# Gated cross-attention block: rows of ones by engine copies, a written-out opening, three loads on ScalarE's DMA queue

## The chip, the cores and the metric

One core of one Trainium2 chip. The metric is device time in microseconds (us) of one execution of the program; lower is better. Engines are called PE (TensorE), ACT (ScalarE), DVE (VectorE), POOL (GpSimd) and SP (SyncE, which here only issues transfers).

## What is computed

For each of 16 batches, x has 112 rows of 256, ctx has 375 keys of 256, and there are 16 heads of 16:

```python
q = layernorm(x) @ Wq.T + bq ; k = v = ctx @ Wq.T + bq
scores = where(mask == 0, -1e9, q k^T / 4) ; p = softmax(scores) ; a = (p v) @ Wo.T + bo
x1 = x + tanh(g_xattn) * a
l = layernorm(x1) ; q_l = round(l / (amax_row(l) / 127)) ; q_r = round(rhs / (amax_col(rhs) / 127))
out = x1 + tanh(g_ffn) * (q_l @ q_r) * scale_l * scale_r
```

All inputs are float32, the mask int32 (its values here are all ones). The FFN is an int8 product that is done exactly in bf16.

## The kernel before

Each engine has its own instruction list, written out by hand. Order between engines is kept by semaphores alone, so an instruction that waits holds up everything behind it on its engine.

The work is laid out in periods t = -3 to 17 of 12 units u. In period t, PE does the transposed scores of batch t (`scores_t`, into `st_ps`, two banks), ACT their exponentials (`exp`), PE the products with v (`pv`); beside that the plain scores of batch t + 1 (`row_scores`, three banks `rows_ps`), whose masked row maxima DVE takes (`max_of_row`, 256 in all), and "jobs" for other batches from the table `JOBS`: the two halves of the key projection of batch t + 3 (`k0`, `k1`), transposes of x normalised (`xt`) and the query projection (`qp`) of t + 3, value transposes (`v0` to `v2`) of t + 2, the transposes of the maxima (`m0`, `m1`), the output side of batch t - 1 and the FFN of batch t - 2. A unit of PE is: the row scores of its heads (`ROW_HEADS` says how many), one group of transposed scores, its jobs, and every third unit the products with v. Jobs alternate between two PSUM banks, so a job waits until the job two before it has been read out. Periods -3 and -2 only run jobs (`FIRST_JOBS`, `JOBS`), period -1 also takes the row scores of batch 0.

Keys and queries are split into three bf16 parts (high, mid, low): ACT reads the projection out of PSUM (`k_copy`, `q_copy`) and casts the high part (`k_high`), POOL subtracts (`k_rest_of`, `q_rest_of`), DVE casts the mid part (`k_mid`, `q_mid`), POOL makes the low part (`k_low`, `q_low_of`). SP then copies the parts into `k_stack` and `q_stack` (`fill_stack`, 6 copies for each of k and q in a batch). In these stacks 96 rows are the terms of the product; three more rows of `k_stack` are ones and the matching rows of `q_stack` are minus the row maximum in three parts, so that `scores_t` comes out with the maximum already taken off. The maxima get there by `split_max` (POOL), `m0`/`m1` (PE), `max_copy` (ACT) and `max_rows` (SP).

In the kernel before, the three rows of ones are written by three transfers from `ones_bf` (L311) after the constants are ready. SP issues everything: first Wq, ctx 0, bq, x 0, the FFN weight, ctx 1, the masks of batches 0 to 3, both gates and bo (L299 to L308), then the ones, then the stacks. The other masks and Wo are issued by SP in periods -1 and 0. ACT's second block of the opening is `gate()` (L647), which waits for the gates and bo and stands ahead of every `q_copy`. The FFN weight is quantised by DVE in period -3 (`ffn_weight`), transposed by the job `rt` in period -2, and its scales are spread by the job `sc` in period -2 (read by `ffn_scale_row`). At the far end, DVE takes the statistics of the last batch (`spread_of_x1`, `centre`, `quant_scale_last`) in units 10 and 11 of period 16, behind `ffn_scale` of batch 14 in unit 7.

## Time and profile before

| | us |
|---|---|
| median of 3 runs (lowest to highest) | 303.02 (302.57 to 304.13) |
| the profiled execution, its own time | 304.17 |
| span of its trace, first to last instruction | 302.4 |
| PE busy in the span | 273.1 (90%) |
| DVE, ACT, POOL busy | 229.3, 181.2, 175.3 |

The profile is one execution: every instruction with its start, its length and what it waited for. Times in it count from the start of the span. PE's granted clock is shown as a share of full speed. A busy PE is not PE at its peak, since matmuls are pipelined; idle time of an engine matters only where another waits for it.

### The profile page before, as it was taken

The page shows a single profiled execution, that of the slowest core. Times are in us where ns is not written, and L with a number is a line of the kernel's source. Part 1 is how long each engine was busy: PE and PEld are TensorE (multiplying, and loading weights), DVE is VectorE, ACT ScalarE, POOL GpSimd, SP SyncE. Part 2 cuts the span into 40 slices and gives each one's busy share as a digit, 9 for nine tenths or more (in the row PEclk, how much of TensorE's full clock was granted, in tenths as well). Part 3 has the DMA queues.
Part 4 walks back from the last instruction along what each step waited for, and adds up shares of the span by engine and source line. Part 5 has one row for each costly group of instructions (what it writes and reads, how often), then busy time and mean ns, then how long its engine had stood idle before and what let it go on. Part 6 is the DMA issues. An engine that isn't in the chain of part 4 may idle for free.

```text
span 302.4 us, 9683 instructions
## 1 busy us (share of the span) xinstructions
PE 273.1 (90%) x3269; PEld 194.9 (64%) x3269; DVE 229.3 (76%) x796; ACT 181.2 (60%) x452; POOL 175.3 (58%) x424
## 2 busy tenths in 40 slices
PE   8459769999999999999999999999999999998841
PEld 7236446766767676767777776777676767766520
DVE  1624947686888888898979797889787988986443
ACT  1344256654767676767676766767676767666510
POOL 3344655452768676676757575757675857544220
PEclk9956999999999999999999999999999999999975
DMA  7965794973463546455455445545546334400101
GB/s 217 126 126 157 193 230 126 264 188 87 105 183 105 156 125 172 118 127 153 111 166 132 131 126 142 141 122 147 144 113 173 104 106 106 134 1 3 34 0 33
DMA packets 37969, 38.74 MB, mean 128 GB/s; under 512 B 17712, under 2 KB 35488, under 8 KB 37920
## 3 DMA queue, kind: packets, MB, share of 16 engines
q1 hardware_dynamic: 37920, 38.12, 48.8%
q8 instruction: 27, 0.44, 0.6%
q14 instruction: 22, 0.18, 0.2%
HBM read 11.57 MB, written 1.84 MB: 44 GB/s over the span
## 4 chain that ended last, share of the span: by engine, by line
PE 61%; DVE 9%; DMA 8%; issue 8%; POOL 5%; ACT 5%; SPq 4%; POOLq 0%; ACTq 0%; DVEq 0%
PE job_ps L358 21%; PE o_ps L358 11%; PE st_ps L358 11%; PE rows_ps L358 10%; DMA q_stack<-m_t 4%; DVE masked_scores L718 4%; DMA bo_row<-bo_in 4%; PE job_ps L371 4%; SPq L279 2%; ACT p_t L564 2%; PE job_ps L399 2%; ACT k_part L579 2%; PE job_ps L420 1%; DVE q_low L826 1%; PE job_ps L406 1%
## 5 line engine op out<-in xcount | busy, mean ns | idle before, releaser
L718 DVE CUSTOM_DVE_ANT_0 masked_scores<-rows_ps,penalty 112x375 bf16<-112x375 f32 x256 | 131.3, 544 | 32.0 <-PE rows_ps L358 31.4
L564 ACT ACTIVATE p_t<-st_ps 128x448 f32<-128x448 f32 (+1 forms) x192 | 103.6, 542 | 40.0 <-PE st_ps L358 39.5
L358 PE MATMUL rows_ps<-k_stack,q_stack 96*112 96x375 bf16 x256 | 76.3, 338 | 1.7 <-DVE row_max L718 1.3
L358 PEld LDWEIGHTS st_ps<-q_stack,k_stack 99*128 99x128 bf16 x768 | 55.5, 99 | 28.7 <-ACT p_t L564 6.7
L358 PE MATMUL st_ps<-q_stack,k_stack 99*128 99x112 bf16 x768 | 69.4, 212 | 3.8 <-DMA q_stack<-m_t 1.8
L358 PE MATMUL job_ps<-ctx_sb,wq_sb 128*128 128x375 f32 x128 | 50.9, 523 | 0.2 <-DVE scale_row L884 0.2
L358 PE MATMUL o_ps<-p_t,v_ones 128*17 128x112 f32 (+1 forms) x1536 | 50.2, 261 | 0.1
L358 PEld LDWEIGHTS rows_ps<-k_stack,q_stack 96*112 96x112 bf16 x256 | 29.0, 128 | 20.1 <-issue 8.6
L358 PEld LDWEIGHTS o_ps<-p_t,v_ones 128*17 128x17 f32 (+1 forms) x1536 | 33.4, 97 | 11.7 <-issue 6.6
L960 POOL TENSOR_TENSOR k_part<-k_rest,k_part 128x375 bf16<-128x375 f32 x32 | 28.6, 894 | 20.5 <-DVE k_part L727 16.6
L572 ACT ACTIVATE k<-job_ps,bq_sb 128x375 f32<-128x375 f32 x32 | 18.4, 575 | 32.6 <-PE job_ps L358 32.5
L952 POOL TENSOR_TENSOR k_rest<-k,k_part 128x375 f32<-128x375 f32 x32 | 28.0, 874 | 6.6 <-ACT k_part L579 6.2
L358 PEld LDWEIGHTS job_ps<-ctx_sb,wq_sb 128*128 128x128 f32 x128 | 23.5, 203 | 10.4 <-issue 2.0
L371 PE MATMUL job_ps<-ident,k 128*128 128x128 f32 (+1 forms) x96 | 20.7, 300 | 5.6 <-ACT q L606 5.6
L1010 POOL TENSOR_SCALAR var<-mv 112x1 f32<-112x1 f32 x16 | 3.2, 202 | 36.7 <-DVE mv L799 36.7
L718 DVE DVE_READ_ACCUMULATOR2_ANT row_max<- 112x1 f32 x256 | 21.0, 82 | 0.0
L588 ACT COPY v_ones<-job_ps 128x256 f32<-128x256 f32 (+1 forms) x48 | 17.6, 367 | 2.9 <-PE job_ps L371 2.3
L358 PE MATMUL job_ps<-y_t,wq_sb 128*128 128x112 f32 x128 | 17.9, 284 | 1.3 <-ACT y_t L597 1.3
L358 PE MATMUL job_ps<-wo_sb,attn_t 128*112 128x256 f32 x64 | 17.2, 392 | 0.5 <-ACT attn_t L632 0.5
L358 PEld LDWEIGHTS job_ps<-y_t,wq_sb 128*128 128x128 f32 x128 | 16.1, 196 | 2.1 <-ACT k L572 1.5
L371 PEld LDWEIGHTS job_ps<-ident,k 128*128 128x128 f32 (+1 forms) x96 | 11.9, 161 | 7.6 <-ACT q L606 5.8
L579 ACT CAST k_part<-k 128x375 bf16<-128x375 f32 x32 | 16.3, 510 | 0.5
(98 smaller groups left out, 388.2 us busy)
## 6 DMA issues: line engine op xcount, KB each, us to landing
k_stack<-k_part SPq DMA_DIRECT2D x96, 192.0 KB, 3.0
ctx_sb<-ctx_t_in SPq DMA_DIRECT2D x16, 375.0 KB, 3.5
q_stack<-q_part SPq DMA_DIRECT2D x96, 56.0 KB, 2.4
mask_sb<-mask_in SPq DMA_DIRECT2D x4, 656.2 KB, 7.4
x_sb<-x_in SPq DMA_DIRECT2D x8, 224.0 KB, 3.6
out_dram<-final SPq DMA_DIRECT2D x7, 224.0 KB, 2.8
q_stack<-m_t SPq DMA_DIRECT2D x32, 5.2 KB
wq_sb<-wq_t_in SPq DMA_DIRECT2D x1, 256.0 KB, 2.6
```

What stands on the lines that cost most here:

```text
L279: sp.dma_start(dst[i:TERMS:len(parts), b % NB4, :, :, :].rearrange("d h a n -> d (h a n)"), src[:, b % 2, part, :, :].rearrange("p a n -> ...
L358: return nc.tensor.matmul(out_, lhs_t, rhs, start=start, stop=stop, skip_group_check=True)
L371: ins = nc.tensor.transpose(job_bank(f"v{c}", b)[0:CHUNK[c], a * P:(a + 1) * P], k32[:, b % 2, a, c * P:c * P + CHUNK[c]], ident[:, :])
L399: ins = nc.tensor.transpose(job_bank("ot", b)[0:S, g * P:(g + 1) * P], o_t[:, g * S:(g + 1) * S], ident[:, :])
L564: nc.scalar.activation(p_t[0:CHUNK[c], n % NP_, :], st_ps[n % NT][0:CHUNK[c], 0:G * S], ACT.Exp).then_inc(s_p, 1)
L572: nc.scalar.activation(k32[:, b % 2, a, :], job_bank(f"k{a}", b)[:, 0:KEYS], ACT.Identity, bias=bq_sb[:, a:a + 1]).then_inc(s_read[f"k{a}" ...
L579: nc.scalar.copy(k_part[:, b % 2, HI, a, 0:KEYS], k32[:, b % 2, a, :]).then_inc(s_khi, 1)
L588: nc.scalar.copy(v_ones[0:n, b % 4, c, :, 0:DK].rearrange("k (a h) d -> k a h d", a=DC), job_bank(f"v{c}", b)[0:n, 0:D].rearrange("k (a d ...
L718: nc.vector.tensor_tensor_reduce(out=masked_scores[:, r % NR, :], in0=rows_ps[r % NR][0:S, 0:KEYS], in1=penalty[:, b, 0:KEYS], scale=1.0, ...
L952: nc.gpsimd.tensor_tensor(k_rest[:, a, :], k32[:, b % 2, a, :], k_part[:, b % 2, HI, a, 0:KEYS], ALU.subtract).then_inc(s_krest, 1)
L960: nc.gpsimd.tensor_tensor(k_part[:, b % 2, LO, a, 0:KEYS], k_rest[:, a, :], k_part[:, b % 2, MID, a, 0:KEYS], ALU.subtract).then_inc(s_klo, 1)
L1010: settle(nc.gpsimd.tensor_scalar(var2[:, :], mv2[:, 1:2], LN_EPS, 1.0, ALU.add, ALU.mult))
```

## The change

- The rows of ones of `k_stack` are no longer transferred. A float32 with the bits of two bf16 ones (`TWO_BF16_ONES`) is written: for slot 0 by one DVE memset of 3 partitions x 3,072 elements, for slots 1 to 3 by two ACT copies each of 3 x 1,536 elements from `one_pairs` (`ones_rows`); slots 1 and 2 at the very start of ACT, slot 3 in units 6 and 9 of period 0.
- Periods -3 and -2 are written out on ACT, DVE and POOL, with the query of batch 0 ahead of its keys; the job tables put `xt`, `qp` before `k0`, `k1` for batch 0 and add tables for periods -2 and -1. `gate()` comes after the keys of batch 1. In period -1 the row scores of heads 0 to 7 come in units 0 to 3.
- SP loads x first and fills the stacks of batch 0 in the order q, k. `max_rows(0, 0)` moves ahead of the low parts of batch 1.
- The masks are loaded in groups of 1, 3, 4, 4 and 4 batches. The FFN weight, all masks but the first group and Wo are issued by ACT, after its first four copies and after ctx 0 has landed.
- DVE quantises the FFN weight in three pieces between steps of batch 1; the jobs `rt` and `sc` with their reads move to period 2, units 0 and 4.
- At the end, DVE's statistics of batch 15 move ahead of `ffn_scale` of batch 14, POOL's `rstd_of_x1` likewise to unit 5, and the last scale is 127 / amax directly.

```diff
+TWO_BF16_ONES = 1.0 + 0x3F80 * 2.0 ** -23
+    GROUPS = ((0, 1), (1, MB)) + tuple((b, b + MB) for b in range(MB, NB, MB))
-        FIRST_JOBS = {4: [("k0", 3)], 5: [("k1", 3)], 6: [("xt", 3)], 10: [("qp", 3)]}
-        ONCE_JOBS = {(0, 0): [("f0", 0)], (0, 8): [("f1", 0)], (1, 3): [("f2", 0)],
-                     (1, 6): [("f3", 0)], (-2, 0): [("rt", 0)], (-2, 7): [("sc", 0)]}
+        FIRST_JOBS = {4: [("xt", 3)], 5: [("qp", 3)], 6: [("k0", 3)], 10: [("k1", 3)]}
+        THIRD_JOBS = {1: [("v0", 2)], 2: [("v1", 2)], 4: [("k0", 3)], 5: [("v2", 2)], 6: [("m0", 1)],
+                      9: [("xt", 3)], 10: [("k1", 3)], 11: [("qp", 3)]}
+        SECOND_JOBS = {1: [("k0", 3)], 2: [("k1", 3)], 3: [("xt", 3)], 4: [("qp", 3)],
+                       6: [("v0", 2)], 7: [("v1", 2)], 8: [("v2", 2)]}
+        ONCE_JOBS = {(0, 0): [("f0", 0)], (0, 8): [("f1", 0)], (1, 1): [("f2", 0)], (1, 6): [("f3", 0)],
+                     (2, 0): [("rt", 0)], (2, 4): [("sc", 0)]}
+        FIRST_ROW_HEADS = (2, 2, 2, 2, 1, 1, 1, 1, 1, 1, 1, 1)
...
+            load_x(0)
             sp.dma_start(wq_sb[:], wq_t).then_inc(s_wq, 16)
+            sp.dma_start(bq_sb[:], bq).then_inc(s_bq, 16)
             load_ctx(0)
-            sp.dma_start(bq_sb[:], bq).then_inc(s_wq, 16)
-            load_x(0)
-            sp.dma_start(rhs_sb[:], rhs_t).then_inc(s_rhs_w, 16)
             load_ctx(1)
-            load_masks(0)
...
-            sp.wait_ge(s_const, 3)
-            for i in range(TERMS, STACK):
-                sp.dma_start(k_stack[i:i + 1, :, :, :, :].rearrange("p j h a n -> p (j h a n)"),
-                             ones_bf[:, :]).then_inc(s_ones, 16)
+            for part in (HI, MID, LO):
+                fill_q(0, part)
+            for part in (HI, MID, LO):
+                fill_k(0, part)
...
+            act.wait_ge(s_pairs, 1)
+            for j in (1, 2):
+                for half in range(2):
+                    ones_rows(j, half)
...
+            act.wait_ge(s_ctx[0], 16)
+            act.dma_start(rhs_sb[:], rhs_t).then_inc(s_rhs_w, 16)
+            for i in range(1, len(GROUPS)):
+                load_masks(i)
+            act.dma_start(wo_sb[:], wo_t).then_inc(s_wo, 16)
...
+            y_copy(0)
+            q_copy(0)
+            k_copy(0, 0)
+            k_high(0, 0)
+            k_copy(0, 1)
+            k_high(0, 1)
+            k_copy(1, 0)
+            k_high(1, 0)
+            k_copy(1, 1)
+            k_high(1, 1)
+            y_copy(1)
+            gate()
+            q_copy(1)
+            for c in range(KC):
+                v_copy(0, c)
...
+                    if t == 0 and u in (6, 9):
+                        ones_rows(3, 0 if u == 6 else 1)
...
+            nc.vector.memset(k_stack[TERMS:STACK, 0, :, :, :].rearrange("p h a n -> p (h a n)").bitcast(F32), TWO_BF16_ONES
+                             ).then_inc(s_ones[0], 2)
+            x_statistics(0)
+            normalise(0)
+            q_mid(0)
+            k_mid(0, 0)
+            k_mid(0, 1)
+            x_statistics(1)
+            make_penalties(0)
+            normalise(1)
+            ffn_weight_scale()
+            k_mid(1, 0)
+            ffn_weight_round()
+            k_mid(1, 1)
+            ffn_weight_int()
...
+                    if u == 4 and t == NB:
+                        gated_residual(t - 1)
+                        spread_of_x1(t - 1)
+                        centre(t - 1)
+                        quant_scale_last()
...
+            rstd_of_x(0)
+            q_rest_of(0)
+            q_low_of(0)
+            for a in range(DC):
+                k_rest_of(0, a)
+            for a in range(DC):
+                k_low(0, a)
+            rstd_of_x(1)
+            for a in range(DC):
+                k_rest_of(1, a)
+            for a in range(DC):
+                k_low(1, a)
+            q_rest_of(1)
+            add_bo(0)
```

## Rows read from the trace of the kernel before

**Rows 1.** The page, part 2: busy tenths and granted clock in 40 slices.

```profile
PE   8459769999999999999999999999999999998841
PEclk9956999999999999999999999999999999999975
```

**Rows 2.** Windows: start:end, length, busy us of PE, PEld, DVE, ACT, POOL, clock, DMA.

```profile
5.00:10.00 5.00, 4.18 (x13) 2.47 (x12) 2.45 (x6) 2.02 (x4) 1.65 (x3) 1.00 1.03 269
30.00:35.00 5.00, 3.45 (x14) 1.81 (x13) 4.97 (x20) 1.50 (x4) 3.00 (x8) 1.00 0.80 217
40.00:45.00 5.00, 4.24 (x40) 2.95 (x36) 2.77 (x10) 2.79 (x7) 2.11 (x5) 1.00 1.07 247
101.20:117.00 15.80, 15.70 (x201) 11.23 (x200) 13.54 (x49) 11.00 (x29) 10.93 (x28) 1.00 0.51 142
```

**Rows 3.** The chain that ended last, in order of time: start, us, what.

```profile
5.34 11.24 DMA bo_row<-bo_in
36.76 2.75 DMA q_stack<-m_t
```

**Rows 4.** Windows of half a microsecond, PE alone: PE busy, granted clock, DMA.

```profile
12.50:13.00 0.50, 0.00 (x0) 1.00 1.18 28
14.00:14.50 0.50, 0.00 (x0) 0.53 0.92 34
27.50:28.00 0.50, 0.50 (x6) 0.82 0.19 55
```

**Rows 5.** Timeline of PE: start, us, engine, line, what [idle before <-releaser].

```profile
24.34 2.87 PE L358 MATMUL job_ps<-ctx_sb,wq_sb 128*128 128x375 f32 x4 [0.20 <-DVE scale_row L884]
27.00 1.37 PE L358 MATMUL job_ps<-y_t,wq_sb 128*128 128x112 f32 x8
36.54 1.43 PE L358 MATMUL job_ps<-ctx_sb,wq_sb 128*128 128x375 f32 x4
39.65 0.35 PE L358 MATMUL st_ps<-ident_bf,penalty 112*128 112x448 bf16 x1 [1.52 <-DMA q_stack<-m_t]
```

**Rows 6.** Timeline of ACT at the start.

```profile
0.72 1.28 ACT L644 ACT_TABLE_LOAD   x1 [0.72 <-PEq L1112]
```

**Rows 7.** Groups by line and shape: busy us, mean ns of one, idle before.

```profile
L960 POOL TENSOR_TENSOR k_part<-k_rest,k_part 128x375 bf16<-128x375 f32 x32 | 28.6, 894 | 20.5 <-DVE k_part L727 16.6 <-issue 3.0 <-POOL k_rest L952 0.9
L579 ACT CAST k_part<-k 128x375 bf16<-128x375 f32 x32 | 16.3, 510 | 0.5
L612 ACT CAST q_part<-q 128x224 bf16<-128x224 f32 x16 | 6.1, 379 | 0.5
```

**Rows 8.** Timeline of SP: two mask loads issued one after the other.

```profile
53.57 0.95 SPq L271 DMA_DIRECT2D mask_sb<-mask_in  x2
```

**Rows 9.** Timeline of DVE in the opening.

```profile
8.42 0.68 DVE L856 TENSOR_REDUCE rhs_amax<-rhs_sb 128x2 f32<-128x512 f32 x1
11.63 0.48 DVE L870 TENSOR_SCALAR scale_diag<-ident,rhs_scale 128x128 f32<-128x128 f32 x2
20.03 1.44 DVE L748 TENSOR_SCALAR y_sb<-x_sb,mv,rstd 112x256 f32<-112x256 f32 x1 [0.79 <-POOL rstd L1006]
28.57 0.55 DVE L718 CUSTOM_DVE_ANT_0 masked_scores<-rows_ps,penalty 112x375 bf16<-112x375 f32 x1 [3.04 <-PE rows_ps L358]
34.25 0.40 DVE L748 TENSOR_SCALAR y_sb<-x_sb,mv,rstd 112x256 f32<-112x256 f32 x1
```

**Rows 10.** Groups by line and shape: the jobs `rt` and `sc`.

```profile
L358 PE MATMUL job_ps<-scale_diag,ones 128*112 128x128 f32 x4 | 1.2, 454 | 0.2 <-ACT k L572 0.2
L490 PE MATMUL job_ps<-ident_bf,rhs_qt 128*128 128x128 bf16 x4 | 0.4, 217 | 0.2 <-DVE rhs_qt L867 0.2
```

**Rows 11.** Timeline of DVE at the end.

```profile
293.33 0.48 DVE L839 SCALAR_TENSOR_TENSOR ffn<-job_ps,row_scale,scale_row 112x256 f32<-112x256 f32 x1 [0.67 <-PE job_ps L358]
293.94 0.83 DVE L819 TENSOR_SCALAR centred<-x,mv 112x256 f32<-112x256 f32 x1
296.83 0.29 DVE L830 TENSOR_SCALAR q_round<-q_low 112x256 f32<-112x256 f32 x1
```

129 lines of the change are left out of this document (68 added, 61 removed).

## The prediction

> **What bounds the kernel now.** I read the 40 slices of the page first [rows 1]. PE is at nine tenths or more from slice 7 to slice 36 and below that on both sides, and its granted clock is half of full in slices 3 and 4 and again at the end. So there are three stages: an opening of some 40 us, a middle where PE sets the pace, and a tail. The windows [rows 2] confirm the middle: 15.70 of 15.80 us of PE busy in one period, DVE 13.54, ACT 11.00, DMA engines half used. There, an instruction added to PE costs its length and one added to another engine costs little. In 30 to 35 us it is DVE that is full (4.97 of 5.00, the row maxima of batch 0). The chain in order of time [rows 3] names two waits of the opening: bo_row landing 11.24 us after its issue, behind which ACT's `gate()` held every query copy, and the transfer of batch 0's maxima into `q_stack` (2.75), on which the first transposed scores at 39.65 waited 1.52 [rows 5]. Everything after that point is one long stretch of PE work, so what the opening is worth is how far that 39.65 moves.
>
> PE's clock matters in the opening. It fell at 14.0, after PE had gone idle before 12.5, and came back around 27.6 [rows 4], with PE busy without a gap since 24.34. Between, half of a key projection takes 2.65 (24.34 to the next matmul at 27.00), and at full clock about 1.35 of the 1.43 shown [rows 5].
>
> **The opening, engine by engine.** The ones transfer and the wait for bo go off the path of the query. What takes their place is on ACT. The table load ends at 2.00 [rows 6]. Then come four copies of 1,536 elements. No row shows this size: the casts of 224 and 375 elements take 0.379 and 0.510 [rows 7], 0.87 ns per element, which gives 1.52 each, about 5.9 with a little overlap; if length did not count they would take 2.0 together. I take 5.9, because both casts lie on that line. So 7.9. Behind them ACT issues six loads, at 0.48 each as SP's mask loads show [rows 8], with the gaps 0.5: 3.0, so 10.9. Scaling bq and `y_copy(0)` end at 11.5, though I estimate x, its statistics and the transpose to be ready around 7, with DVE's memset of slot 0 done before that. So "query first" starts at 11.5, not at 7, and PE has been idle since about 7; with the clock lost as at 14.0 [rows 4] it works at the low level.
>
> From there the sum is: `qp` of batch 0 at 1.37 [rows 5], to 12.9; first key half 2.65, to 15.55; second half between 1.35 and 2.65, as the clock may come back in it, taken at 2.0, to 17.6; `k_copy` and `k_high` 1.1, to 18.75; `k_rest` 0.87, to 19.6; two `k_low` at 0.89 [rows 7], to 21.4; POOL's two rstd steps for batch 1, one such step long, to 22.3. `normalise(1)` takes 0.40 alone but took 1.44 beside POOL's long subtractions [rows 9], and POOL goes on with `k_rest` of batch 1 at that very moment: to 22.7 or 23.8. Then DVE has the FFN weight (8.42 to 12.11, so 3.7 [rows 9]) and two `k_mid` (0.7) ahead of its first row maximum: 27.15 or 28.2, and 29.3 if `k_mid` and the weight collide with `k_low` as well. In parallel PE does `xt`, `qp` of batch 1 and v of batch 0 with ACT between, some 4 us, and gets to the row scores at 26.7 to 28; the last key copy, issued about 22, lands by 26 and is hidden. I take 28.2 for the first maximum, against 28.57 before [rows 9]: -0.35.
>
> Period -1 itself: from the first maximum to the first transposed scores took 11.1 (28.57 to 39.65). The first eight heads now come in a row, but `split_max` stands on POOL behind `q_low_of(1)`, which waits for DVE's `q_mid(1)` behind head 8. My estimate: eight maxima and one set of statistics 4.4, head 8 and `q_mid` 0.8, `q_low` 0.6, the split 1.3, so 7.1, no earlier than before. SP's `max_rows(0, 0)`, no longer behind the low parts of batch 1, follows PE and ACT at 7.9, and with 2.75 [rows 3] the scores start at 10.7 with PE at full clock. PE is idle for over 2 us before `xt` of batch 1, though, so I expect the clock to fall again and period -1 to open low; with `k0` of batch 2 at 2.65 the row scores lag, and I get 11.3. Opening together: 28.2 + 11.3 = 39.5, **-0.2** (bounds -1.9 and +1.5). The low parts of batch 1, now behind `max_rows`, land just as its row scores want them; up to 0.5 is in the bound.
>
> **The middle.** ACT's two copies of slot 3 are 1.5 each among exponentials. ACT has 30% idle, but the transposed scores of unit u + 2 need the exponential behind the copy, and in unit 6 a `v_copy` stands there too: **+0.5** (0 to 1.1, taken nearer to hidden since two banks cover a unit of 1.3). `rt` and `sc` leave a part of the opening that is already counted and come to period 2, where PE has no slack: 0.4 and, at full clock, half of 1.2 [rows 10], so **+0.9** (0.6 to 1.6, the upper end with DVE's two reads showing). The masks and Wo leave the periods where PE lost 0.76 of 5 us while the DMA engines were full (40 to 45) [rows 2]: **-0.4** (-0.8 to 0). Fewer mask batches in the first penalty and the reordered flag jobs are DVE work of the same total: 0.
>
> **The tail.** Before, DVE's mean and `centred` of batch 15 waited behind `ffn_scale` of batch 14 (from 293.33) and ran beside POOL's addition at 0.83, and rounding ended at 297.12 [rows 11]. After, they follow the statistics (done at 292.66, 0.67 ahead of `ffn_scale` [rows 11]) directly: mean 0.2, `centred` 0.35, then POOL's rstd from 292.95 to 293.75, scales 0.8, `ffn_scale` 0.5, rounding 0.7: 295.8. If POOL's addition slows the rounding instead, 296.3. The rest of the tail is serial: **-1.1** (-0.8 to -1.3).
>
> **Sum.** -0.2 + 0.5 + 0.9 - 0.4 - 1.1 = -0.3. The profiled execution took 304.17, its span 302.4 with 1.8 around it, and lies 1.15 above the median of 303.02; against itself the sum gives 303.9, and against the median, which I predict, **302.7**. A measurement of this kernel can tell about 0.5% (1.5 us) from no change, so this is no change. Chance 0.43.
>
> **Rivals.**
> 1. *Faster: the opening runs clean.* DVE and POOL do not collide, and PE's clock stays up once it is back. Then the first maximum comes at 27.15 and the scores 10.7 later: 302.7 - 1.65 = **301.1**, and if the long ACT copies are shorter than 5.9, lower still. For it: DVE's other `normalise` took 0.40 [rows 9]. Against it: PE's idle stretches. Chance 0.27.
> 2. *Slower: the clock.* PE stays low all through period -1 and into period 0. Both key halves of batch 2 then take 2.65, the scores start 12.8 after the first maximum, not 11.3 (+1.5), and a gap-free stretch like that from 24.34 to 27.6 before the clock returns costs half its length in period 0 (+1.65): **305.9**. It decides as soon as PE reaches period -1 at the low level with row scores that wait for DVE. For it: before, PE was still low at 24.34, though it had been at work on batch 1 since ACT's wait ended [rows 4, 5]. Chance 0.20.
> 3. *The loads of ACT's queue crowd out the stacks.* About 3.04 MB are queued at 8 to 11 us. At 269 GB/s [rows 2] they are through at 19.3 and the query copies of batch 0 push that to 20.6, before the key copies matter. At 217 GB/s they last to 23.4, the last of 1.18 MB of key copies lands near 28.8, and the first maximum slips by 1.0: **303.7**. Chance 0.10. One row bears on it: with SP's queue alone the DMA engines were already at 1.03 of their time in 5 to 10 us [rows 2]. The Trainium skill, "DMA: Bandwidth & Descriptors", section "Issuing engines are not separate DMA queues", says that transfers started by ACT and by SP run on the same 16 engines and interleave, so a second issuing engine only saves issue time. By that rule the second queue brings no bandwidth, and this rival's 303.7 is what it would give; no row of before shows two queues at once.
>
> A change that doesn't do what it says is in the forecast already: the query is first in the list, but ACT is not free for it.
>
> **Chances and range.** Faster by over 0.5% (below 301.5): most of rival 1 and the low end of the forecast, 0.32. Slower by over 0.5% (above 304.5): most of rival 2 and a little of the others, 0.23. Within: 0.45. Range 300.2 to 305.2: it holds the forecast with its bounds, rival 3, rival 1 but for its shortest openings, and the lower half of rival 2.
>
> **What would show it.** ACT's four copies at 1.5 each and `y_copy(0)` near 11.5; clock low when the keys of batch 0 are projected; `normalise(1)` stretched; first row maximum near 28 and first transposed scores near 39.5; the second ones copy in period 0 without a PE wait; `rt` and `sc` adding 0.9 to period 2; the last rounding done about 4.3 after the last residual began, not 5.4. It is wrong if `y_copy(0)` starts near 7, if issuing a load holds ACT for more than 0.5, or if the clock is up from 17 on.

## The result and the profile after

| | us |
|---|---|
| the changed kernel, median of 12 (lowest to highest) | 305.61 (304.00 to 309.36) |
| the kernel before in the same session, median of 12 | 302.70 (300.33 to 304.75) |
| ratio, 95% interval | 1.0078 (1.0049 to 1.0108) |
| the profiled execution of the changed kernel, and its span | 304.64, 302.8 |

An execution over 1.5% above the fastest of its kernel counts as slow, and the ratios, but not the medians, leave it out. The change made the kernel slower by about 0.8%, and 305.6 lies 2.9 above the forecast of 302.7 and above its range (to 305.2). The two profiled executions hide this: 304.64 against 304.17, spans 302.8 and 302.4. The one of before is above its kernel's median, the one of after is below its own.

The page of the changed kernel, part 2, 40 slices of 7.57 us, which answers [rows 1]; DMA is the busy share of the 16 DMA engines in tenths, GB/s what they moved:

```profile
PE   6647889999999999999999999999999999998851
...
PEclk9985799999999999999999999999999999999965
DMA  6999664353363455454445455553636433400101
GB/s 187 245 239 247 139 174 119 97 144 100 105 175 101 120 158 128 139 134 135 133 137 150 124 135 148 140 148 107 183 104 170 118 106 105 132 3 3 34 0 32
```

The middle is as it was. In the opening the low clock has moved from slices 3 and 4 to slices 4 and 5, and the DMA engines are full in slices 2 to 4. The windows of the changed kernel (columns as in [rows 2]) show the latter more closely:

```profile
5.00:10.00 5.00, 1.23 (x5) 0.61 (x4) 1.13 (x4) 2.68 (x3) 0.75 (x2) 1.00 0.87 248
10.00:15.00 5.00, 4.45 (x14) 3.45 (x15) 0.28 (x1) 1.79 (x6) 0.82 (x2) 1.00 1.08 236
15.00:20.00 5.00, 3.41 (x11) 1.71 (x9) 2.33 (x5) 3.98 (x8) 3.84 (x5) 1.00 1.09 241
20.00:25.00 5.00, 1.57 (x7) 1.28 (x7) 4.08 (x8) 0.96 (x3) 3.15 (x6) 0.58 1.12 241
25.00:30.00 5.00, 3.96 (x14) 2.32 (x13) 3.23 (x7) 2.00 (x6) 2.33 (x4) 0.50 1.09 246
30.00:35.00 5.00, 4.93 (x15) 3.04 (x15) 4.57 (x21) 0.74 (x2) 1.00 (x3) 0.56 1.00 200
40.00:45.00 5.00, 4.17 (x37) 2.80 (x34) 4.17 (x13) 3.30 (x9) 3.25 (x10) 1.00 0.78 229
```

From 10 to 30 us the DMA engines have no free time, at about 240 GB/s. The chain of the changed kernel that ended last, in order of time (as [rows 3]), passes through that:

```profile
2.02 4.89 ACT k_stack L657 x4
6.94 0.45 ACTq L667
...
8.48 0.85 ACTq L667
9.36 0.51 ACTq L673
10.55 2.06 PE job_ps L367 x8
...
20.21 0.61 SPq L289
20.86 8.08 DMA k_stack<-k_part
28.98 0.57 PE rows_ps L367
29.58 0.55 DVE masked_scores L757
```

bo is gone from the chain. In its place stand ACT's copies and loads, SP's issues of the twelve copies of batch 0, and the last key copy, which took 8.08 us to land where such a copy takes 3.0 in the median. PE itself waited for it only at the end. It was done with its jobs at 28.20:

```profile
28.98 1.77 PE L367 MATMUL rows_ps<-k_stack,q_stack 96*112 96x375 bf16 x4 [0.78 <-DMA k_stack<-k_part]
```

The DMA queues of the changed kernel, and two issues with KB each and the median time from issue to landing:

```profile
q1 hardware_dynamic: 35472, 34.93, 42.7%
q10 hardware_dynamic: 2032, 3.04, 4.5%
...
mask_sb<-mask_in ACTq DMA_DIRECT2D x3, 656.2 KB, 10.6
...
wo_sb<-wo_t_in ACTq DMA_DIRECT2D x1, 256.0 KB, 13.6
```

q10 is ACT's queue: 3.04 MB on it, all issued between 6.5 and 9.9 us. SP queues nearly as much ahead of the first row scores (x, Wq, two contexts, bo, one mask, six query and six key copies: 3.1 MB by their KB). 6.1 MB at 245 GB/s are 25 us, most of the time up to 28.9, where the last key copy lands.

### The profile page after: what moved, and what is told of

Read it like the earlier page. It is cut to its first block, busy times and chain, and to the rows that moved or that the text cites. A ratio compares the mean times of both kernels' runs of the same rounds, so it can differ in the third digit from the quotient of the medians.

```text
span 302.8 us, 9692 instructions
## 1 busy us (share of the span) xinstructions
PE 274.5 (91%) x3269; PEld 196.0 (65%) x3269; DVE 234.6 (77%) x798; ACT 189.8 (63%) x458; POOL 175.3 (58%) x425
## 3 DMA queue, kind: packets, MB, share of 16 engines
q10 hardware_dynamic: 2032, 3.04, 4.5%
## 4 chain that ended last, share of the span: by engine, by line
PE 58%; issue 10%; DVE 9%; POOL 7%; ACT 6%; DMA 4%; SPq 4%; ACTq 1%; POOLq 0%; DVEq 0%
PE job_ps L367 19%; PE o_ps L367 10%; PE rows_ps L367 10%; PE st_ps L367 10%; DVE masked_scores L757 4%; SPq L289 4%; PE job_ps L380 3%; DMA k_stack<-k_part 3%; DMA q_stack<-m_t 2%; ACT k_stack L657 2%; ACT p_t L574 2%; ACT k_part L589 2%; PE job_ps L408 1%; POOL final L1096 1%; PE job_ps L429 1%
## 5 line engine op out<-in xcount | busy, mean ns | idle before, releaser
L367 PE MATMUL rows_ps<-k_stack,q_stack 96*112 96x375 bf16 x256 | 77.6, 345 | 1.3 <-DMA k_stack<-k_part 0.8
L367 PE MATMUL job_ps<-ctx_sb,wq_sb 128*128 128x375 f32 x128 | 48.1, 502 | 0.0
L582 ACT ACTIVATE k<-job_ps,bq_sb 128x375 f32<-128x375 f32 x32 | 18.4, 574 | 26.0 <-PE job_ps L367 25.5
L367 PE MATMUL job_ps<-y_t,wq_sb 128*128 128x112 f32 x128 | 19.5, 300 | 3.1 <-ACT y_t L607 3.1
L380 PE MATMUL job_ps<-ident,k 128*128 128x128 f32 (+1 forms) x96 | 21.5, 308 | 0.3 <-ACT q L616 0.3
L367 PEld LDWEIGHTS job_ps<-y_t,wq_sb 128*128 128x128 f32 x128 | 17.2, 209 | 3.8 <-ACT y_t L607 2.9
L1035 POOL TENSOR_TENSOR q_part<-q_rest,q_part 128x224 bf16<-128x224 f32 x16 | 9.8, 612 | 9.6 <-DVE q_part L772 9.6
```

The lines of the kernel that those rows point to most:

```text
L367: return nc.tensor.matmul(out_, lhs_t, rhs, start=start, stop=stop, skip_group_check=True)
L380: ins = nc.tensor.transpose(job_bank(f"v{c}", b)[0:CHUNK[c], a * P:(a + 1) * P], k32[:, b % 2, a, c * P:c * P + CHUNK[c]], ident[:, :])
L582: nc.scalar.activation(k32[:, b % 2, a, :], job_bank(f"k{a}", b)[:, 0:KEYS], ACT.Identity, bias=bq_sb[:, a:a + 1]).then_inc(s_read[f"k{a}" ...
L1035: nc.gpsimd.tensor_tensor(q_part[:, b % 2, LO, :, :], q_rest[:, :, :], q_part[:, b % 2, MID, :, :], ALU.subtract).then_inc(s_qlo, 1)
```

## Experiments

The traces are compared by two points: the start of the first row scores, and of the max-transpose of batch 0 on PE (35.68 in the first trace of before). Ratios are to the kernel before in the same session, with their 95% interval; that kernel's median was 302.16 beside `e1` to `e4`, 301.61 beside `e5` to `e8`, 302.85 beside `e9` to `e12` and 302.68 beside `e13` to `e15`. Medians are of 12 executions, but of 4 to 6 for `e2`, `e6` to `e9`, `e11` and `e12`. A trace is one execution.

| kernel | first row scores | max-transpose | median us | ratio |
|---|---|---|---|---|
| before, first trace; second trace (`e5`) | 28.21; 26.86 | 35.68; 35.38 | | |
| `e1` before + tail | 23.43 | 33.17 | 301.88 | 1.0003 (0.9964 to 1.0043) |
| `e4` before + `rt`, `sc` moved | 25.08 | 34.90 | 303.11 | 1.0037 (1.0009 to 1.0066) |
| `e10` before, gate late | 23.95 | 32.91 | 301.10 | 0.9970 (0.9928 to 1.0012) |
| `e15` the same + tail | 24.21 | 33.46 | 302.15 | 0.9991 (0.9948 to 1.0033) |
| changed, first trace; second (`e9`) | 28.98; 29.90 | 36.77; 37.73 | 305.61; 306.89 | 1.0078 (1.0049 to 1.0108); 1.0182 (1.0125 to 1.0239) |
| `e2` slot 3 early | 29.79 | 37.59 | 304.69 | 1.0106 (1.0062 to 1.0149) |
| `e3` loads late, on SP | 25.75 | 33.67 | 303.40 | 1.0052 (1.0017 to 1.0087) |
| `e6` loads behind the keys | 29.02 | 38.89 | 306.77 | 1.0209 (1.0140 to 1.0278) |
| `e7` PE kept busy | 31.07 | 39.35 | 305.44 | 1.0139 (1.0062 to 1.0216) |
| `e8` loads spread, PE busy | 25.09 | 32.93 | 307.55 | 1.0212 (1.0146 to 1.0278) |
| `e11` early `normalise(1)` | 29.90 | 37.69 | 305.98 | 1.0160 (1.0109 to 1.0212) |
| `e12` gaps filled | 30.42 | 38.78 | 307.12 | 1.0155 (1.0086 to 1.0224) |
| `e13` 1.97 MB of masks not loaded | 27.87 | 35.88 | 301.05 | 0.9944 (0.9909 to 0.9980) |
| `e14` loads behind the copies of batch 0 | 21.69 | 30.46 | 300.64 | 0.9934 (0.9891 to 0.9976) |

### The parts one by one

`e1_tail_only`: the kernel before with the change's tail.

```diff
-                    if u == (10 if t < NB else 4) and has(t - 1):
+                    if u == 10 and has(t - 1) and t < NB:
                         gated_residual(t - 1)
...
+                    if u == 4 and t == NB:
+                        gated_residual(t - 1)
+                        spread_of_x1(t - 1)
+                        centre(t - 1)
+                        quant_scale_last()
...
```

> The kernel before with the tail edits alone (DVE's statistics of batch 15 ahead of ffn_scale of batch 14, POOL's rstd of batch 15 in unit 5, scale as 127 / amax). Theory A (the parts add up: work put into the full middle costs more than opening and tail give): 0.6 to 1.1 us faster than before, ratio 0.9965 to 0.998. Theory B (ACT's loads crowd the DMA engines of the opening) and theory C (PE's clock in the opening) say the same of this run. If it is no faster, the changed kernel's tail gain in its profile is an accident of its clock.

In the trace the tail takes 7.35 us from the start of the last residual to the end of the last sum, 8.33 before: the microsecond is there. In the times it isn't seen (1.0003), though an interval of 0.4% on each side, 1.2 us, doesn't exclude it either. What stands out is the opening. Its code is that of before, and the row scores began at 23.43, not 28.21.

`e4_rt_sc_moved`: the kernel before with `rt` and `sc` in period 2.

```diff
-                     (1, 6): [("f3", 0)], (-2, 0): [("rt", 0)], (-2, 7): [("sc", 0)]}
+                     (1, 6): [("f3", 0)], (2, 0): [("rt", 0)], (2, 4): [("sc", 0)]}
...
-        WEIGHT_UNIT, ROWS_UNIT, SCALE_UNIT = (-3, 7), (-2, 1), (-2, 7)
+        WEIGHT_UNIT, ROWS_UNIT, SCALE_UNIT = (-3, 7), (2, 0), (2, 4)
```

> The kernel before with the jobs rt and sc and their reads moved to period 2 and nothing else. Theory A: period 2 grows by 0.7 to 0.9; the opening of before loses sc's 1.2 us on PE and the wait for its read, but the first row scores then wait for the stacks instead, so in all 0.0 to 0.9 slower, ratio 1.000 to 1.003. If the opening keeps what it is relieved of, 0.9 faster, 0.997. Theories B and C make no difference here.

The two halves of period 2 are longer by 0.22 and 0.50: 0.72. The ratio says 1.1 us (0.3 to 2.0).

`e2_slot3_early`: the changed kernel with the slot-3 copies on ACT behind `k_high(1, 1)`.

```diff
             k_high(1, 1)
+            ones_rows(3, 0)
+            ones_rows(3, 1)
             y_copy(1)
...
-                    if t == 0 and u in (6, 9):
-                        ones_rows(3, 0 if u == 6 else 1)
```

> The changed kernel with slot 3's two ACT copies moved from units 6 and 9 of period 0 into ACT's idle stretch of the opening, behind k_high(1, 1). Theory A: the two copies cost 0.8 to 1.5 us between exponentials, so this is 0.8 to 1.5 faster than the changed kernel, ratio to before 1.003 to 1.005, and the stretch between the first maxima transposes of batches 0 and 1 is back near 16.3. Theories B and C: no difference from the changed kernel, 1.008.

From the second max-transpose of batch 0 to the first of batch 1 it takes 7.42, as before; with the change 8.02. So the first copy in period 0 costs 0.6, and the second nothing (9.78 and 9.79 to the next one). No more than that was in it, and the times do not show it: at 1.0106 this kernel too is slower than before.

`e3_late_loads`: the changed kernel with ACT issuing the FFN weight and the masks of batches 1 to 3 only; SP issues the rest in periods -1 and 0.

```diff
+                for i in {-1: (2,), 0: (3, 4)}.get(t, ()):
+                    bs = slice(*GROUPS[i])
+                    sp.dma_start(mask_sb[:, bs, :], mask[bs].rearrange("b s k -> s b k")).then_inc(s_mask[i], 16)
+                if t == 0:
+                    sp.dma_start(wo_sb[:], wo_t).then_inc(s_wo, 16)
...
-            for i in range(1, len(GROUPS)):
-                load_masks(i)
-            act.dma_start(wo_sb[:], wo_t).then_inc(s_wo, 16)
+            load_masks(1)
```

> The changed kernel with the masks of batches 4 to 15 and Wo issued by SP in periods -1 and 0, as before; ACT issues only the FFN weight and the masks of batches 1 to 3. Theory B: the last key copy of batch 0 lands some 3 us after its issue and not 8, the first row scores do not wait for it, ACT has four issues (2 us) less, and the first transposed scores come 1.5 to 3 us earlier: ratio to before 0.998 to 1.003. Theory A: at most 0.5 faster than the changed kernel, 1.006 to 1.008, as DVE and the clock hold the opening. Theory C: 1.005 to 1.008.

The opening is 3.1 us earlier: this is the first sign that the loads are the cause. But the lead is lost in period 0. In its PE timeline:

```profile
48.88 0.36 PE L372 MATMUL st_ps<-ident_bf,penalty 112*128 112x448 bf16 x1 [2.57 <-DMA q_stack<-m_t]
```

The maxima of batch 0, 5 KB issued at 43.27, landed at 48.9, behind a mask load of 656 KB issued at 37.01 and the copies of batch 2. The ratio, 1.0052, lies between what theories B and A expected. Later alone is not enough: it matters what the loads then stand in front of.

### The opening of before

`e5_before_again`: the kernel before, a second trace.

> The kernel before, unchanged, for a second trace of its opening. Theory 0 (the profiled execution that the sum stood on had a late opening, and the usual one is 1 to 3 us earlier): the max-transpose of batch 0 starts at 33 to 35 (35.68 in the first trace), bo_row lands before 16.6, span 300.5 to 301.5. Rival (the opening of before is the same each time and the 2 to 3 us lie elsewhere): 35.5 to 36, span 302 to 302.5.

This execution took 304.66, near the first (304.17), so the late opening comes back. PE's wait in it, and the same wait in the trace of `e1`, from their PE timelines:

```profile
18.92 1.12 PE L371 MATMUL job_ps<-ident,k 128*128 128x128 f32 x4 [7.65 <-ACT q L606]
```

```profile
15.47 1.11 PE L371 MATMUL job_ps<-ident,k 128*128 128x128 f32 x4 [3.25 <-ACT q L606]
```

Behind `gate()`, that is behind bo [rows 3], PE waits 7.65 us in one execution and 3.25 in another. So the opening of before differs from execution to execution. Whether that makes its times scatter from 298.8 to 308.4 is not shown.

`e10_before_gate_late`: `gate()` moved to unit 8 of period -2.

```diff
                             y_copy(t + 3)
-                            gate()
                         continue
+                    if (t, u) == (START + 1, 8):
+                        gate()
```

> The kernel before with gate(), which waits for bo_row, moved on ScalarE from behind y_copy(0) to unit 8 of period -2, so that no query copy stands behind bo. Base theory (before's opening hangs on when bo lands, 14.5 to 18 in its traces, and that wait is what its executions scatter by): the wait of 3.25 to 7.65 us ahead of the transposes of batch 0 shrinks to under 2, the max-transpose of batch 0 starts at 29.5 to 32 (33.2 to 35.7 with the wait), mean clock 0.968 or more, time 298.0 to 300.0, and less scatter. Rival (the wait is cover for the transfers of the rows of ones, which end no earlier): max-transpose at 33 to 34, time 301.5 to 302.5.

Neither theory has it right. The wait for bo is gone, and the next one is a transfer:

```profile
23.95 0.66 PE L358 MATMUL rows_ps<-k_stack,q_stack 96*112 96x375 bf16 x3 [3.67 <-DMA q_stack<-q_part]
```

The windows of this kernel say what the DMA engines were doing:

```profile
8.00:12.00 4.00, 1.74 (x13) 1.44 (x14) 3.67 (x11) 2.05 (x6) 0.90 (x2) 0.97 1.11 190
12.00:16.00 4.00, 3.59 (x14) 2.23 (x11) 2.33 (x8) 1.12 (x4) 3.41 (x6) 0.60 1.15 45
```

Full at 45 GB/s: this is when the rows of ones land, three transfers of 48 KB that take 10.1 us in the median from their issue at 5.75 to 7.6. They cost this kernel some 4 us of all 16 engines. The gain over before, 0.3%, is within the interval. The base theory also expected less scatter, which is not seen: eleven executions lie between 298.76 and 306.51, and one took 430.17 at a granted clock of 0.56.

### Clock or transfers

With the change PE is idle from 18.4 to 22.9 and its clock is at the lower level from 20.8 to 34.4. The mean granted clock of its 12 timed executions is 0.949 in the median; that of before is 0.960 to 0.966, by session. So two theories stood: the clock costs the time, or PE waits for transfers and the clock falls because it waits.

`e9_after_again`: the changed kernel, a second trace.

> The changed kernel, unchanged, beside the kernel before in the same session. Clock theory (at equal clock the two kernels take the same time; the changed one spends more of its span at the lower level of TensorE's clock): mean granted clock of its executions 0.945 to 0.952 against 0.960 to 0.967 for before, time 304.5 to 306.0, and in the trace a low stretch of the opening longer than the 13.6 us (20.8 to 34.4) of the first trace or its start elsewhere. Rival (a fixed loss on the chain, whatever the clock): the same clock for both kernels, 0.956 to 0.962, and still 2 to 3 us between them.

The clocks are as the clock theory expects (0.946 against 0.960), the time, 306.89, is above its range. In the trace `y_copy(0)` is at 11.42, the clock is low for the keys of batch 0 and again from 23 to 37, and the loads hold ACT longer:

```profile
7.14 2.88 ACTq L667 DMA_DIRECT2D mask_sb<-mask_in  x4
...
10.06 1.08 ACTq L673 DMA_DIRECT2D wo_sb<-wo_t_in  x1
...
11.42 0.34 ACT L607 COPY y_t<-job_ps 128x224 f32<-128x224 f32 x1
```

The row scores of this trace waited for no transfer, and its chain up to them passes through ACT's copies and loads, PE at the low level and `normalise(1)`:

```profile
24.75 0.61 PE L387 MATMUL job_ps<-ident,y_sb 112*128 112x112 f32 x2 [4.49 <-DVE y_sb L787]
...
29.90 1.78 PE L367 MATMUL rows_ps<-k_stack,q_stack 96*112 96x375 bf16 x4
```

The last two key copies of batch 0, issued at 21.50 and 22.14, took 6.9 and 7.7 to land, so they were there just before PE was. In this execution the key copies and PE's own chain hold the row scores about equally; the next runs pull the two apart.

`e7_pe_kept_busy`: products of the array of ones, never read, in PE's gaps (3 behind the first 10, 5 ahead of `qp(0)`, 9 ahead of `xt(1)`).

```diff
-        WARM_UP = 10
+        WARM_UP = 13
...
+                        for _ in range({("qp", 0): 5, ("xt", 1): 9}.get((kind, b), 0)):
+                            mm(st_ps[0][:, 0:P], ones[:, :], ones[:, :])
                         bank_free(kind, b)
```

> The changed kernel with products of the array of ones (results never read) in TensorE's three gaps of the opening: 3 more behind the first 10, 5 ahead of the first query projection, 9 (4.2 us by 4.64 for 10) ahead of the transposes of batch 1. Theory 3 (the clock that falls to 0.50 at 20.8 and stays there to 34.4 costs the opening): granted clock 1.00 through 20 to 34, row scores of batch 0 and k0(2) at the times they have at full clock, max-transpose of batch 0 1.5 to 2.5 earlier than 36.77, time 303.0 to 304.0. Theories 1 and 2 (issues, or DMA, hold the chain): clock up, max-transpose within 0.5 of 36.77, time 305 to 306.

The 9 products took 2.17 and not 4.2, so the gap was half filled; the clock fell later, after 26, and PE then waited 2.75 for a key copy. The traced execution took 309.03 where the median is 305.44, so little hangs on it. `e12_gaps_filled` does it properly:

```diff
+                            for _ in range(8 if (t, h) == (-1, 0) else 0):
+                                mm(st_ps[0][:, 0:P], ones[:, :], ones[:, :])
                             row_scores(t + 1, h)
...
+                        for _ in range({("xt", 1): 18}.get((kind, b), 0)):
+                            mm(st_ps[0][:, 0:P], ones[:, :], ones[:, :])
                         bank_free(kind, b)
```

> The changed kernel with products of the array of ones (results never read) in the gaps only: 18 (4.3 us at full clock) ahead of the transposes of batch 1, where TensorE is idle for 4.5, and 8 (1.9) ahead of the first row scores. Nothing else moves. Clock theory: the clock stays at full through 20 to 35, max-transpose of batch 0 1 to 2.5 earlier than 36.77, mean clock 0.965 or more, time 302.5 to 304.0. Rival (the chain, not the clock): clock up, time 305 to 306.5.

Windows of `e12`:

```profile
20.00:24.00 4.00, 3.99 (x36) 3.80 (x35) 3.16 (x5) 1.08 (x2) 3.48 (x6) 1.00 1.13 239
24.00:28.00 4.00, 2.29 (x15) 1.66 (x16) 3.83 (x11) 2.39 (x8) 1.17 (x3) 1.00 1.11 234
28.00:32.00 4.00, 3.38 (x25) 2.69 (x25) 2.62 (x8) 0.46 (x2) 2.04 (x3) 1.00 1.08 244
```

The clock is at full level from 17 to 39, the mean clock of its executions is 0.968, above that of before, and the kernel is no faster than the changed one (307.12 and 306.89 in one session). The row scores start at 30.42 and still end a wait for a key copy (0.29, behind the last of the added products). So the clock alone does not make the loss: with a higher mean clock than before, the kernel takes 1.6% more. In this trace the clock was still low for the first keys of batch 0 (0.50 from 12 to 16), so what that stretch costs is not excluded.

`e11_early_norm1`: statistics and `normalise(1)` directly behind those of batch 0 on DVE, its rstd likewise on POOL.

```diff
             normalise(0)
+            x_statistics(1)
+            normalise(1)
             q_mid(0)
```

> The changed kernel with statistics and normalise of batch 1 right behind those of batch 0 on VectorE (rstd of batch 1 likewise on GpSimd), where both engines stand idle from 7 to 14. Clock theory: TensorE's idle stretch from 18.4 to 22.9 shrinks to about 1.2, normalise(1) takes 0.4 where it took 1.72, the clock stays up past 20.8, max-transpose of batch 0 1.5 to 3 earlier than 36.77, mean clock 0.96 or more, time 302.0 to 303.5. Crowding theory (the first row scores wait for the last key copy at about 28.9 in any case): TensorE is then idle from about 23 to 29, the clock falls there, max-transpose within 0.7 of 36.77, time 304.5 to 306.

PE gets to the row scores earlier and waits there:

```profile
29.90 1.77 PE L367 MATMUL rows_ps<-k_stack,q_stack 96*112 96x375 bf16 x4 [5.53 <-DMA k_stack<-k_part]
```

The wait is 5.53 where the first trace of the change had 0.78 and the start is no earlier than in `e9`, though PE was done with its jobs at 24.4. In the traces with all six loads queued like this the last key copy lands at 29 to 31, however early PE is.

`e6_loads_behind_keys`: ACT issues the four masks and Wo behind `k_high(1, 1)`.

```diff
-            for i in range(1, len(GROUPS)):
-                load_masks(i)
-            act.dma_start(wo_sb[:], wo_t).then_inc(s_wo, 16)
...
             k_high(1, 1)
+            for i in range(1, len(GROUPS)):
+                load_masks(i)
+            act.dma_start(wo_sb[:], wo_t).then_inc(s_wo, 16)
             y_copy(1)
```

> The changed kernel with the four mask loads and Wo issued by ScalarE behind k_high(1,1), in a stretch where it waits for the transposed rows of batch 1, not ahead of y_copy(0). The same bytes, 10 us later, still in front of the first scores. Theory 1 (the issues themselves hold ScalarE ahead of y_copy(0)): y_copy(0) at 7.9 (10.16 with the change), keys 2.3 earlier, max-transpose of batch 0 at 34.0 to 34.8 (36.77), time 303.0 to 303.6. Theory 2 (the bytes crowd the DMA engines while the key copies of batch 0 and 1 go): the last key copy still takes about 8 us to land, and the max-transpose comes at 36 to 37; time 305 to 306. Theory 3 (the clock): as theory 2, with the gain of 2.3 given back because the clock is low when the keys are projected.

`y_copy(0)` moved to 8.09, so the issues did hold ACT for 2 us, and nothing came of it. The keys were done earlier, their copies went out from 15.96 to 20.31 and met the masks, issued at 17.96. The row scores waited 1.92 for a key copy, to 29.02, and from the chain of `e6`:

```profile
21.32 12.24 DMA x_sb<-x_in
```

x of batches 2 and 3, on which DVE's statistics wait between the row maxima, took 12.24 to land. So the bytes cost more here than the issues gave back. They were queued 10 us later than with the change, beside other copies, so the run does not price the issues by themselves.

`e8_spread_and_busy`: masks 1 to 3 behind `k_high(1, 1)`, 4 to 7 behind `v_copy(0, 2)`, the rest in periods -1 and 0, all from ACT; slot 3 behind `v_copy(0, 2)`; 3 more products at the start and 9 ahead of `xt(1)`.

```diff
...
             k_high(1, 1)
+            load_masks(1)
             y_copy(1)
...
                 v_copy(0, c)
+            load_masks(2)
+            ones_rows(3, 0)
+            ones_rows(3, 1)
...
+                    if (t, u) == (-1, 6):
+                        load_masks(3)
+                    if (t, u) == (0, 3):
+                        load_masks(4)
...
```

> The changed kernel with everything put right that the theories name: only the FFN weight ahead of y_copy(0); masks of batches 1 to 3 behind k_high(1,1), 4 to 7 behind v_copy(0,2), 8 to 11 in period -1, 12 to 15 and Wo in period 0, all on ScalarE's queue; the slot-3 rows of ones behind v_copy(0,2); TensorE kept busy with 3 more first products and 9 ahead of the transposes of batch 1. If theories 1 to 3 hold and add up: max-transpose of batch 0 at 32 to 33, no stall in period 0, time 300.0 to 301.5, below the kernel before. If the later loads collide with the stacks of batches 1 to 3 as in the late-loads run: max-transpose early but its lead lost by batch 2, time 303 to 304.

The row scores start at 25.09 with no wait and the first max-transpose comes at 32.93, as expected; the second comes 13.1 us later (8.2 with the change). In that stretch PE waits several times, longest at 38.14 (1.90), once for a key copy of batch 1 (0.67, at 40.40), and its clock is low from 39 to 49. The masks of batches 8 to 11, issued at 33.19, share the DMA engines there with the low key part of batch 1, which goes out only after the maxima of batch 0. But from 42 to 49 PE is busy throughout, at a granted clock of 0.50, with the DMA engines at 0.29 and then 0.20 of their time. The same four products before and after the clock comes back, from the PE timeline:

```profile
45.49 0.58 PE L367 MATMUL st_ps<-q_stack,k_stack 99*128 99x112 bf16 x4
...
49.92 0.36 PE L367 MATMUL st_ps<-q_stack,k_stack 99*128 99x112 bf16 x4
```

There the waits are over, and it is the clock that costs time. The lead of 4 us on the changed kernel's opening ends in a time 6 us above before.

### The bytes alone, and a version without the collision

`e13_masks_left_out`: the masks of batches 4 to 15 are not loaded; those of batches 0 to 3 stand in for them. All else is as changed.

```diff
-            for i in range(1, len(GROUPS)):
-                load_masks(i)
+            load_masks(1)
...
+                src = bs if i < 2 else slice(0, MB)
```

> The changed kernel without the loads of the masks of batches 4 to 15 (1.97 MB, three of ScalarE's six issues); the masks of batches 0 to 3 stand in for them, so everything else is done as with the change. Crowding theory: at the 245 GB/s of the opening 1.97 MB are 8.0 us of transfers, of which those queued ahead of the last key copy of batch 0 go away; the first row scores of batch 0 start at 24 to 25.5 (28.98 with the change), bound by TensorE and its feeders, no longer by the copy, max-transpose at 33 to 34, nothing lost later, time 302.0 to 303.0. If only the three issues on ScalarE counted (1.5 to 2 us): row scores at 27 to 28, time 303.5 to 304.5. Clock theory: the low stretch of 13 us stays as long and the time at 305 or more.

301.05: 4.6 less than the changed kernel had in the first session (ratios 0.9944 and 1.0078), and 0.6% below before, which does load these masks. The time is better than the crowding theory expected, the trace is not: the traced execution (302.61, the longest of the 12) had its row scores at 27.87, where the rival of the three issues put them, and its max-transpose at 35.88. They waited for no transfer; the low clock of the keys of batch 0, from 9 to 15, made them late, and PE again stood idle for 4.49 before `xt` of batch 1. Windows of `e13`, to be held against those of the changed kernel:

```profile
12.00:16.00 4.00, 4.00 (x9) 2.14 (x8) 0.49 (x2) 1.43 (x4) 2.11 (x3) 0.59 0.54 131
16.00:20.00 4.00, 2.29 (x8) 1.05 (x6) 2.24 (x5) 3.04 (x6) 2.57 (x4) 1.00 0.57 154
```

The DMA engines are half idle now, and the last two key copies of batch 0 took 3.3 and 3.4 to land; with the change the last three took 7.3 to 8.1. The trace shows 0.9 to 1.9 us of the gain up to the max-transpose; what the other executions gained beyond that was not traced.

`e14_loads_in_idle_time`: all loads but the FFN weight back on SP, the first group behind the copies of batch 0, the next behind the key copies of batch 1 that go before the low part, the rest and Wo in period 0; the low parts of batch 1 ahead of the maxima of batch 0; `normalise(1)` early as in `e11`; slot 3 behind `v_copy(0, 2)`.

```diff
                     fill_k(t + 2, MID)
+                    if t == -1:
+                        load_masks(2)
                     fill_q(t + 2, MID)
+                    fill_k(t + 2, LO)
+                    fill_q(t + 2, LO)
                 if t < 0 and has(t + 1):
                     max_rows(t + 1, 0)
-                if has(t + 2) and t + 2 >= 1:
-                    fill_k(t + 2, LO)
-                    fill_q(t + 2, LO)
...
+                if t == -2:
+                    load_masks(1)
+                if t == 0:
+                    load_masks(3)
+                    load_masks(4)
+                    sp.dma_start(wo_sb[:], wo_t).then_inc(s_wo, 16)
...
```

> The changed kernel with its loads in stretches where the DMA engines are idle: masks 1 to 3 on SyncE's queue behind x of the second pair, masks 4 to 7 ahead of the middle query parts of batch 1, masks 8 to 15 and Wo in period 0 as in the kernel before, low parts of batch 1 back ahead of the maxima of batch 0, the FFN weight alone on ScalarE's queue, normalise(1) early as in the run before, the slot-3 rows of ones behind v_copy(0,2). Crowding theory: first row scores at 22 to 24.5, max-transpose at 31 to 32.5, 7.4 from m1(0) to m0(1), time 299.0 to 301.0, at or below the kernel before. Rival (the loads collide with the stacks of batch 1 wherever they stand before period 1): the lead is lost again by m0(1), time 302 to 304.

The first row scores in its PE timeline, and four windows:

```profile
21.69 0.69 PE L378 MATMUL rows_ps<-k_stack,q_stack 96*112 96x375 bf16 x3 [1.03 <-DMA k_stack<-k_part]
```

```profile
8.00:12.00 4.00, 3.74 (x12) 2.79 (x13) 0.69 (x2) 1.18 (x4) 1.23 (x3) 0.60 0.38 127
12.00:16.00 4.00, 4.00 (x14) 2.24 (x13) 0.62 (x2) 3.21 (x6) 2.65 (x4) 0.98 0.36 86
...
24.00:28.00 4.00, 3.95 (x12) 2.53 (x13) 3.97 (x17) 0.74 (x2) 0.75 (x2) 0.50 1.11 258
28.00:32.00 4.00, 3.54 (x15) 1.83 (x15) 2.50 (x11) 1.65 (x5) 2.85 (x8) 0.84 1.10 253
```

Row scores 7.3 us earlier than with the change, max-transpose 6.3, and 7.41 from the second max-transpose to the next: nothing is lost in period 0. At 300.64 it is faster than both kernels, by 0.7% (0.2 to 1.1) against before; the traced execution, at 298.27, is among its fastest. The stretches that the masks were moved to are not idle: the DMA engines are full from 24 to 32, and have time to spare from 8 to 16. What is different is the order: the last two key copies of batch 0 landed after 3.4 and 3.5; the masks are issued behind them. Nearly all of the change is in this kernel. Besides the places of the loads it has three more edits: `normalise(1)` early and slot 3 early, which gained nothing by themselves with the loads in place (`e11`, `e2`), and the order of the low parts, which was not tried alone. How much of the 7.3 us is due to each was not taken apart; in the times, leaving the masks out (`e13`, 0.9944) gives about the same as this.

`e15_gate_and_tail`: the edits of `e10` and of `e1` together.

> The kernel before with gate() late and with the tail of the change, nothing else of it: the two edits that gained in the traces. Span of the tail from last residual to last sum 7.35 (8.33 before), opening as with gate() late alone (max-transpose at 32.9 or before): time 299.5 to 301.0, ratio to before 0.990 to 0.997. If the tail's microsecond is not there in timed executions: as with gate() alone, 301.1.

302.15, 0.9991: not the sum of the two gains seen in the traces. In its trace the last max-transpose comes at 275.05 (274.79 in `e10`), so nothing ahead of the tail explains it. In the traces the tail's gain is always there: 7.34 to 7.36 us in all 13 with the new tail, 8.14 to 8.33 in the 4 without. The stretch ahead of it, from the last max-transpose to the last residual, takes 12.91 to 14.11 with either tail, and such differences between executions are as large as the gain. Two comparisons of times did not show it, so what it is worth there stays open.

## Why the prediction was wrong

**Which step failed: the key copies "hidden", and the opening that the sum was held against.** The prediction had the last key copy of batch 0 issued at about 22, landing by 26 and hidden behind row scores at 26.7 to 28. It was issued at 20.86 and landed at 28.94. In the first trace PE came to the row scores late as well and waited 0.78 for it, in the second not at all; a PE that was early waited 5.53 (`e11`). In seven traces with all six loads on ACT's queue ahead of it or beside it (both of the change, `e2`, `e6`, `e7`, `e11`, `e12`) the row scores started at 28.98 to 31.07; with fewer bytes out by then, at 25.75 (`e3`), 25.09 (`e8`), 27.87 (`e13`) and 21.69 (`e14`). Without the masks of batches 4 to 15 the same kernel is at 0.9944 of before (`e13`), with them at 1.0078 and 1.0182. So rival 3's crowding was what happened, and I gave it 0.10 and a slip of 1.0; the loads also held ACT longer than forecast. Its arithmetic of the queue was nearly right (3.04 MB; 28.8 for the last landing, 29.0 if the sum is redone, 28.94 measured). What it lacked was the opening it should have been held against, and that the same queue also holds x of the next pair. By the rule of the Trainium skill that stood beside it ("DMA: Bandwidth & Descriptors", section "Issuing engines are not separate DMA queues") a second issuing engine brings no bandwidth. The trace agrees: 1.08 to 1.12 of the engines' time from 10 to 30 us at about 240 GB/s with two queues, and 269 with SP's alone [rows 2].

**The base.** The sum was made against one execution in which bo landed 11.24 us after its issue, with the first row maximum at 28.57 [rows 3, 9]. I carried the difference to the median as if the changed kernel's opening would move with it. Three further traces with that opening (in `e4` without `rt` and `sc`) have the first row maximum at 23.81 (`e1`), 25.46 (`e4`) and 27.22 (`e5`). The change takes away the wait for bo, which differs from execution to execution, and puts the loads in its place: 29.58 and 30.50 in its two traces. Against the traced execution that was a small loss, against the others 2 to 7 us at this point. The bounds of the opening, -1.9 to +1.5, came from the same execution and could not hold it. At the first transposed scores the opening term was forecast as -0.2 (39.5 against 39.65) and measured as +1.5: 0.7 of the difference is the changed kernel (40.2, the mean of two traces), and 1.0 the base (38.7, the mean of four).

**The opening's own steps** held one by one, with errors that cancelled. ACT's copies took 1.47 each (1.5); `y_copy(0)` ended at 10.51 and 11.76 (11.5). Single loads held ACT for up to 0.85 and 1.24, not 0.5, which the prediction had named as a sign of being wrong. `normalise(1)` was stretched to 1.72. PE stood idle before `xt` of batch 1, for 4.50. The clock was low for the keys of batch 0 in the second trace and high in the first. The first row maximum was 1.4 late (29.58 for 28.2), period -1 was 1.3 shorter (10.0 for 11.3), so that the first transposed scores came at 39.56 where 39.5 was forecast. A forecast point that is hit can rest on two errors; the second trace has 40.77.

**Slot 3, +0.5:** 0.6, on the first copy alone. **`rt` and `sc`, +0.9:** 0.72 in the trace and 1.1 (0.3 to 2.0) by the times of `e4`. **Tail, -1.1:** 1.0 in the traces. On the DVE timeline of the changed kernel the steps of batch 15 no longer wait for `ffn_scale` of batch 14, against [rows 11]:

```profile
293.15 0.48 DVE L829 SCALAR_TENSOR_TENSOR x<-job_ps,tanh_g,x_bo 112x256 f32<-112x256 f32 x1 [2.39 <-PE job_ps L367]
...
294.34 0.35 DVE L858 TENSOR_SCALAR centred<-x,mv 112x256 f32<-112x256 f32 x1
...
296.11 0.47 DVE L878 SCALAR_TENSOR_TENSOR ffn<-job_ps,row_scale,scale_row 112x256 f32<-112x256 f32 x1
...
296.88 0.69 DVE L869 TENSOR_SCALAR q_round<-q_low 112x256 f32<-112x256 f32 x1
```

Rounding ends at 297.57, 4.4 after the residual began (4.3 forecast). **Loads out of periods 0 and 1, -0.4:** not settled. From the first max-transpose of batch 1 to that of batch 2 every trace of the change has 18.79 or 18.80, and those of before have 18.61 or 19.63, so the sign depends on which execution is taken.

**Rival 2** named a time close to the one measured, 305.9, and the low clock it speaks of is there, from 20.8 to 34.4. Its mechanism is not the cause by itself: with that stretch at full level (`e12`) the time did not fall. PE's clock fell after PE had stood idle since 18.4, waiting for `normalise(1)`. **Rival 1** needed an opening that nothing held; `e14` comes near it (300.64, with 301.1 forecast).

**What stays open.** The sum by the traces, opening +1.5 (mean of two traces of the change, 40.2, against 38.7, the mean of the four first transposed scores with before's opening: 39.65, 36.70, 38.91, 39.46), ones +0.6, `rt` and `sc` +0.7, tail -1.0, is +1.8. The first session measured +2.9 between the medians, the second a ratio of 1.0182. Some 1 us or more is in executions that were not traced, and why the two sessions differ was not found. How much of the loss is the wait for copies, how much ACT's longer issues and how much the clock that follows was not taken apart; that it goes with the mask loads is shown (`e13`).

## To carry to other kernels

Work out the bytes queued ahead of the transfer that the chain needs, over all queues together, and divide by the rate the trace shows: a load that is moved to another engine's queue still stands in front of it. Issue it behind the transfers that the chain waits for, or where the DMA engines' share is low. Before a sum is carried from a profiled execution to a median, ask whether the wait that it removes had its usual length there. A low clock may come from waiting; fill the gaps with idle work once and see whether the time follows.

## What the runs showed of the hardware

- A DMA issue is not of fixed length. ACT's mask loads held it for 0.45 to 0.85 in the first trace of the change and up to 1.24 in the second, Wo's for 1.08 there and 2.05 in `e11`; before, SP's took 0.48 [rows 8]. The long ones come late in a row of loads on one queue. Full DMA engines alone do not do it: in `e8` a single mask load took 0.32 to issue at 25.07, with the engines at 1.10 of their time from 24 to 28.
- The rows of ones as transfers kept the 16 DMA engines full at 45 GB/s (`e10`, 12 to 16 us), a fifth of what they moved elsewhere. Written by engines the same rows cost, on three partitions:

```profile
L657 ACT COPY k_stack<-one_pairs 3x1536 f32<-3x1536 f32 x6 | 8.5, 1466 | 0.1
...
L934 DVE MEMSET k_stack<- 3x3072 f32 x1 | 2.6, 2618 | 0.7 <-issue 0.7
```

- That is 0.95 ns per element on ACT and 0.85 on DVE with three partitions at work. ACT's casts on 128 partitions gave 0.87 [rows 7], and DVE's memset of 128 x 512 in the same trace took 0.48, which is 0.94. The few partitions saved nothing on ACT and little on DVE. What the exchange is worth by itself was not tested; `e14`, which has it without the crowded queue, is faster than before.
